# Where y0 is applied in a graph network's attention edges: four ScalarE scalings of a weight block in PSUM instead of one VectorE product of the radial inputs

## The chip, the cores and the metric

One core of a Trainium2 chip runs the whole program in one launch. The metric is the device time of that launch in microseconds (us). The kernel before takes 7580.55 us, the median of three runs (7576.22 to 7588.29).

## The reference

A graph of 6250 nodes (64 scalars and 32 vectors of three components each) and 206,250 edges, sorted by their target, goes through two layers with a normalisation after each. The first layer is graph attention. For every edge it gathers the source's and the target's mapped features, adds them to a message (s, v), and forms a tensor product with the edge's direction (y0, y1), weighted by a linear map of 16 radial inputs:

```
w1 = rbf @ W_rbf                       # 224 columns: ss 64, sv 64, vs 32, vv0 32, vv1 32
out_s = [w_ss * s * y0,  w_vv0 * dot(v, y1) / sqrt3]
out_v = [w_sv * s (x) y1,  w_vs * v * y0,  w_vv1 * cross(v, y1) / sqrt2]
```

Only the blocks w_ss (64 columns) and w_vs (32 columns) meet y0, one number per edge. From these products come the attention scores, and, after a gate, a second tensor product with the values. A softmax over the edges of each target and a weighted sum follow; the second layer is a convolution over the same edges.

## The kernel before, in words

The program runs its stages one after the other: input maps, attention edges, softmax, aggregation, output, convolution edges, output. The change lies in the attention edges (`attention_edges`) and in the two functions that lay out its inputs and weights (`lay_inputs`, `lay_pack`).

The stage handles 404 tiles of 512 edges, four rows of 128 edges side by side in the 128 partitions. Each engine has its own program, a function `body(m)`; `loop` calls it once for each m, unrolled by four inside a hardware loop. The engines are coupled by semaphores alone, and each runs its instructions strictly in the order written. In one turn m an engine works on several tiles, each at another point of its way: `t = m + 1` is a tile just coming in, `t = m - 5` one about to leave. So the work is pipelined over some ten turns, and the order of the lines in `body` is the order on the engine.

The steps that matter here, in one turn m:

- **SyncE** loads indices, radial inputs (`rin`, L438, tile m+4), three copies of the edge directions (`y_early` for tile m+3, `y_mid`, `y_late`) and stores the values. `rin` holds 256 columns: 128 of radial inputs (each twice), 128 of y0 and ones.
- **GpSimd** gathers the source and target rows of a tile, four indirect DMAs each (L471, L475).
- **VectorE** forms the first product of tile m. L545, L548, L551 and L554 multiply the radial weights in PSUM (`b_w`) by the message, its vectors, the cross product and the dot product; L554 raises `first_done`. Next come two outer products of tile m-3 (L560), then `rbfy` for tile m+2: L566 multiplies the radial inputs by y0 or by one. L572 to L577 finish the second product of tile m-3; L577 raises `rest_done`, on which TensorE starts its next turn. L582 copies the directions of tile m-2 into PSUM (`yb`) and waits for `yy_kept` of that tile. L589 to L608 belong to tiles m-6 and m-3, L497 opens the next turn, and L535 adds the two gathered rows of the tile to come.
- **TensorE** in one turn: transposes and maps of older tiles, then the transposes of `first` (L616), and near the end the radial weights of tile m+1 (L698, four matmuls into `b_w`). `b_w` is one buffer of two PSUM banks, so L698 waits for `first_done` of tile m.
- **ScalarE** empties what TensorE wrote. Near the end of its turn stand: `keep1(t, 0)` and `keep1(t, 1)` of tile m-1 (L711), `keep_values(t, 1)` of tile m-5 (L730, L731), the copy of |y|^2 into `y_mid` for tile m-2 (L778, raises `yy_kept`), and `keep1(t, 2)` of tile m-1 (L711 again). Earlier in its turn it multiplies the gated values by y0, a scale per partition, in four activations from SBUF to SBUF (L761).

In the input stage ScalarE has two activations of 96x128 from PSUM, L213 with scale and bias operands, L215 with a scale operand.

Of the kernel before, what the change touches and what calls it, by code (L numbers as in the profile page):

```python
# [21 lines left out]
ALU = mybir.AluOpType  # L22
# [5 lines left out]
P = 128  # L28
# [333 lines left out]
def attention_edges(nc, g):  # L362

    w, psum, banks, io = g["w"], g["psum"], g["banks"], g["io"]
    with ExitStack() as ctx:
# [3 lines left out]
        def sem(name):  # L369
# [4 lines left out]
        y_late = [sb(f"y_late{u}", [P, 4, 7]) for u in range(4)]  # L374
        from_src = [sb(f"from_src{u}", [P, 4, C]) for u in range(4)]
        from_dst = [sb(f"from_dst{u}", [P, 4, C]) for u in range(4)]
        rin = [sb(f"rin{u}", [P, 256]) for u in range(4)]
        rbfy = [sb(f"rbfy{u}", [P, P]) for u in range(2)]
        work = [sb(f"work{u}", [P, 4, C + V3]) for u in range(2)]
        diag, plus, plus2 = (sb(x, [P, 4, 3, CV]) for x in ("diag", "plus", "plus2"))  # L380
        first = [sb(f"first{u}", [P, 4, 352]) for u in range(2)]
# [10 lines left out]
        hout = [sb(f"hout{u}", [P, 4, C]) for u in range(4)]  # L392
        first_t = [sb(f"first_t{b}", [P, 512]) for b in range(3)]
        second_t = [[sb(f"second_t{b}", [P, 512]) for b in range(3)], [spare[:, 6432 + 512 * b:6944 + 512 * b] for b in range(3)]]
        idx_in, early_in, mid_in, late_in, rin_in, gathered = ([sem(f"{x}{u}") for u in range(4)] for x in (
            "idx_in", "early_in", "mid_in", "late_in", "rin_in", "gathered"))
        stored = [sem(f"stored{u}") for u in range(4)]
        filled, may_gather = sem("filled"), sem("may_gather")

        ya_done, yb_done, yc_done, summed, spread, outer_done, cross_done, dot_done, first_done = (sem(x) for x in (  # L400
            "ya_done", "yb_done", "yc_done", "summed", "spread", "outer_done", "cross_done", "dot_done", "first_done"))
        gate_done, diag2_done, outer2_done, rest_done, scored_done, logit_done, path2_done, values_done = (sem(x) for x in (
            "gate_done", "diag2_done", "outer2_done", "rest_done", "scored_done", "logit_done", "path2_done", "values_done"))

# [22 lines left out]
        with nc.Block() as block:  # L427
            @block.sync
            def _(sp):
                def body(m):  # L430
                    t = m + 5
                    if t.inside(SUPER):
                        wait(sp, gathered[t.slot4], 128 * t.quarter)
                        sp.dma_start(idx[t.slot4][:, :], io["eidx"][t.n]).then_inc(idx_in[t.slot4], 16)
                    t = m + 4
                    if t.inside(SUPER):
                        wait(sp, spread, t.n - 3)
                        sp.dma_start(rin[t.slot4][:, :], io["rin"][t.n]).then_inc(rin_in[t.slot4], 16)  # L438
                    t = m + 3
                    if t.inside(SUPER):  # L440
                        wait(sp, ya_done, t.n - 3)
                        sp.dma_start(y_early[t.slot4][:, :, :].rearrange("p k j -> p (k j)"), io["ey7"][t.n])\
                            .then_inc(early_in[t.slot4], 16)
                    t = m
                    if t.inside(SUPER):
                        wait(sp, yb_done, t.n - 3)
                        wait(sp, scaled, t.n - 3)
                        sp.dma_start(y_mid[t.slot4][:, :, :].rearrange("p k j -> p (k j)"), io["ey7"][t.n])\
                            .then_inc(mid_in[t.slot4], 16)
                    t = m + -3  # L450
                    if t.inside(SUPER):
                        wait(sp, yc_done, t.n - 3)
                        sp.dma_start(y_late[t.slot4][:, :, :].rearrange("p k j -> p (k j)"), io["ey7"][t.n])\
                            .then_inc(late_in[t.slot4], 16)
                    t = m + -7
                    if t.inside(SUPER):
                        sp.wait_ge(values_done, t.n + 1)
                        sp.dma_start(g["h_dram"][t.n].rearrange("p (k c) -> p k c", k=4), hout[t.slot4][:, :, :])\
                            .then_inc(stored[t.slot4], 16)
                loop(sp, body, -5, SUPER + 7, SUPER, 4)  # L460
                for u in range(4):
                    sp.wait_ge(stored[u], 16 * (SUPER // 4))
# [18 lines left out]
            def _(dve):  # L481
# [9 lines left out]
                def body(m):  # L491
# [46 lines left out]
                    if t.inside(SUPER):  # L538
                        dve.wait_ge(dot_done, 2 * t.n + 1)
                        wait(dve, first_done, t.n)  # L540
                        dve.tensor_tensor(dot[:, :, :], partial[:, :, :], diag[:, :, 2, :], ALU.add).then_inc(dot_done, 1)
                        out = first[t.slot]
                        dve.wait_ge(pe_weights, t.n + 1)
                        wait(dve, pe_turned, 3 * t.n - 3)
                        dve.tensor_tensor(out[:, :, 0:384 - P].rearrange("p k (a c) -> p k a c", c=CS)[:, :, 0:4:3, :],  # L545
                                          b_w[:, :, 0:P].rearrange("p k (a c) -> p k a c", a=2),
                                          work[t.slot][:, :, 0:CS].unsqueeze(2).to_broadcast([P, 4, 2, CS]), ALU.mult)
                        dve.tensor_tensor(comps(out[:, :, 256:352]), b_w[:, :, 192:224].unsqueeze(2).to_broadcast(three),  # L548
                                          comps(work[t.slot][:, :, CS:C]), ALU.mult)
                        dve.wait_ge(cross_done, t.n + 1)  # L550
                        dve.tensor_tensor(comps(out[:, :, 96:192]), b_w[:, :, 160:192].unsqueeze(2).to_broadcast(three),  # L551
                                          comps(work[t.slot][:, :, C:C + V3]), ALU.mult)
                        dve.wait_ge(dot_done, 2 * t.n + 2)
                        dve.tensor_tensor(out[:, :, CS:96], b_w[:, :, P:160], dot[:, :, :], ALU.mult).then_inc(first_done, 1)  # L554
                    t = m + -3
                    if t.inside(SUPER):
                        dve.wait_ge(cross_done, last(t.n + 4, 1))
# [1 line left out]
                        for d, out in ((0, plus2[:, :, :, :]), (1, minus)):  # L559
                            ins = dve.tensor_tensor(out, gated[t.slot4][:, :, 0:3, :], window(yb, d), ALU.mult)  # L560
                        ins.then_inc(outer2_done, 1)
                    t = m + 2
                    if t.inside(SUPER):
                        dve.wait_ge(rin_in[t.slot4], 16 * (t.quarter + 1))
                        wait(dve, pe_weights, t.n - 1)
                        dve.tensor_tensor(rbfy[t.slot][:, :], rin[t.slot4][:, 0:P], rin[t.slot4][:, P:256], ALU.mult)                            .then_inc(spread, 1)  # L566
                    t = m + -3
                    if t.inside(SUPER):
                        rest = second[t.slot]
# [35 lines left out]
                    if t.inside(SUPER):  # L605
                        dve.wait_ge(scored_done, t.n + 1)
                        wait(dve, logit_kept, t.n - 1)
                        dve.tensor_reduce(logit[t.slot][:, :], scored[:, :, :].rearrange("p k (h a) -> p (k h) a", a=18), AX, ALU.add)                            .then_inc(logit_done, 1)  # L608
                loop(dve, body, -2, SUPER + 6, SUPER, 4)

            @block.tensor
            def _(pe):
# [42 lines left out]
                def body(m):  # L655
# [35 lines left out]
                        turn(t, 1)  # L691
                    t = m + 1
                    if t.inside(SUPER):
                        pe.wait_ge(spread, t.n + 1)
                        wait(pe, first_done, t.n)
                        for k in (0, 2, 1, 3):
                            q, at = CS * (k // 2), WY * (k % 2)
                            ins = pe.matmul(b_w[:, k, :], rbfy[t.slot][q:q + CS, :], w("wy")[q:q + CS, at:at + WY], start=True, stop=True)  # L698
                        ins.then_inc(pe_weights, 1)
                    t = m + -1  # L700
                    if t.inside(SUPER):
# [5 lines left out]
            def _(act):  # L707
# [25 lines left out]
                def body(m):  # L733
# [34 lines left out]
                    if t.inside(SUPER):  # L768
                        wait(act, pe_mapped, 2 * t.n)
                        keep1(t, 0)  # L770
                        keep1(t, 1)
                    t = m + -5
                    if t.inside(SUPER):
                        keep_values(t, 1)
# [8 lines left out]
                    if t.inside(SUPER):  # L783
                        act.wait_ge(logit_done, t.n + 1)
                        act.activation(g["alpha"][:, bass.ds(4 * t.n, 4), :].rearrange("p k h -> p (k h)"), logit[t.slot][:, :], ACT.Copy)                            .then_inc(logit_kept, 1)
                loop(act, body, 0, SUPER + 5, SUPER, 4)


def segment_softmax(nc, g):
# [664 lines left out]
def lay_pack(i):  # L1454
# [12 lines left out]
    ss, sv, vs, vv0, vv1 = rbf[:, :64], rbf[:, 64:128], rbf[:, 128:160], rbf[:, 160:192], rbf[:, 192:224]  # L1467
    for lo in (0, 32, 64, 96):
        here = W["wy"][lo:lo + 32, WY * (lo // 32 % 2):WY * (lo // 32 % 2) + WY]
        here[0:16, 0:64], here[0:16, 192:224] = ss, vs  # L1470
        here[16:32, 64:128], here[16:32, 128:160], here[16:32, 160:192] = sv, vv0, vv1
    for name in ("gamma_s", "beta_s"):
        W[name][:CS, 0] = L0[name]
    val, vval = L0["Ws_val"], L0["Wv_val"]
# [40 lines left out]
def lay_inputs(i):  # L1515
# [16 lines left out]
    y7 = y.reshape(SUPER, 4, P, 4)[..., [0, 2, 3, 1, 2, 3, 0]].transpose(0, 2, 1, 3)  # L1532

    rbf = np.pad(np.asarray(i["edge_attr_16"]), ((0, E - EDGES), (0, 0))).reshape(SUPER, 4, P, 16).transpose(0, 1, 3, 2)
    y0 = np.broadcast_to(y[:, :, 0].reshape(SUPER, 4, 1, P), rbf.shape)
    left = np.concatenate([rbf, rbf], 2).reshape(SUPER, P, P)
    right = np.concatenate([y0, np.ones_like(rbf)], 2).reshape(SUPER, P, P)
    query = np.pad(np.asarray(i["edge_attr_64"]), ((0, E - EDGES), (0, 0))).reshape(SUPER, 2, 256, 64)
    query = query.transpose(0, 1, 3, 2).reshape(SUPER, P, 256)
    return dict(  # L1540
        pack=lay_pack(i), x=x, eidx=eidx, dcol=dst.reshape(4 * SUPER, P).T, ey7=y7.reshape(SUPER, P, 28), ey10=ey10, sdst=sdst, dst3=dst3,
        rin=np.concatenate([left, right], 2), yall=y.reshape(4 * SUPER, P, 4).transpose(1, 0, 2),
        query=query)


# [18 lines left out]
```

## Time and profile before

| | before |
|---|---|
| median of 3 runs | 7580.55 us |
| profiled execution, its own time | 7573.3 us |
| its span, first to last instruction | 7571.5 us |
| granted TensorE clock, mean of the span | 0.981 |
| VectorE (DVE) busy | 7331.3 us, 97% |
| TensorE matmuls (PE) busy | 6843.4 us, 90% |
| GpSimd (POOL) busy | 5371.1 us, 71% |
| ScalarE (ACT) busy | 5297.0 us, 70% |
| radial load `ae_rin` | 404 loads of 128 KB |

The page divides the span into 40 equal slices and gives each engine's busy share in tenths: the attention edges are the first 22 or so, with VectorE and TensorE at 9 throughout and ScalarE and GpSimd at 7. In a timeline row the first number is the start, the second the time from start to end; instructions of one engine overlap, so the time from one start to the next (the pitch) is often shorter than the duration. A bracket at the end of a row says how long the engine sat idle before it and what ended the wait. Ends of matmuls are modelled.

### The profile page before, as it was taken

How to read it: one execution, taken by the hardware profiler on the slowest of the kernel's cores; microseconds unless marked ns; L12 is line 12 of the kernel's file. 1: busy time of each engine (PE TensorE's matmuls, PEld its weight loads, DVE VectorE, ACT ScalarE, POOL GpSimd, SP SyncE). 2: the span in 40 equal slices, each digit the busy share in tenths (PEclk: the TensorE clock that was granted, in tenths of full speed). 3: DMA queues.
4: the chain of work that ended last, by engine and by line, in shares of the span. 5: the costliest groups of instructions: out<-in, count | busy, mean ns of one | idle time of the engine just before them, and what ended most of it. 6: DMA issues, size and time to landing. Idle time of an engine off the chain costs nothing. (4 is left out here: it accounts for less than half of the span.)

```text
span 7571.5 us, 205027 instructions
## 1 busy us (share of the span) xinstructions
PE 6843.4 (90%) x48227; PEld 5791.5 (76%) x48227; DVE 7331.3 (97%) x18161; ACT 5297.0 (70%) x18642; POOL 5371.1 (71%) x5500
## 2 busy tenths in 40 slices
PE   5999999999999999999999759987999999999998
PEld 4888888888888888888888758885666666666666
DVE  6999999999999999999999889998999999999998
ACT  3777777777777777777777534436888888888885
POOL 4777777777777777777777436655777777777773
PEclk7999999999999999999999979999999999999999
DMA  4444444444444444444444348753333333333332
GB/s 126 111 113 114 113 114 112 114 112 113 114 112 114 112 114 113 113 113 112 114 112 113 93 143 241 242 164 80 95 96 95 95 95 96 95 95 95 95 96 66
DMA packets 873837, 865.74 MB, mean 114 GB/s; under 512 B 472096, under 2 KB 681376, under 8 KB 873248
## 3 DMA queue, kind: packets, MB, share of 16 engines
q0 software_dynamic: 241920, 413.20, 21.6%
q1 hardware_dynamic: 631264, 447.63, 20.9%
q10 hardware_dynamic: 576, 4.01, 0.1%
q8 instruction: 33, 0.54, 0.0%
q14 instruction: 44, 0.36, 0.0%
HBM read 715.80 MB, written 148.44 MB: 114 GB/s over the span
## 5 line engine op out<-in xcount | busy, mean ns | idle before, releaser
L1240 POOL DMA_INDIRECT agg<-tab_conv,ce_idx x1808 | 1756.3, 971 | 652.7 <-issue 550.2
L475 POOL DMA_INDIRECT ae_from_dst<-tab_dst,ae_idx x1616 | 1635.7, 1012 | 492.3 <-issue 492.3
L471 POOL DMA_INDIRECT ae_from_src<-tab_src,ae_idx x1616 | 1533.8, 949 | 561.3 <-issue 492.1
L1334 PE MATMUL psum<-ce_prod,ce_plain 128*128 128x384 f32 x3616 | 1551.0, 511 | 3.9 <-ACT ce_prod L1310 3.9
L1310 ACT ACTIVATE ce_prod<-ce_raw,ce_y 128x64 f32<-128x64 f32 x5424 | 1465.2, 333 | 0.0
L1336 PEld LDWEIGHTS psum<-ce_prod,ce_plain 128*128 128x128 f32 x3616 | 688.1, 190 | 480.0 <-issue 2.3
L711 ACT ACTIVATE ae_first_t<-psum 128x512 f32<-128x512 f32 (+1 forms) x1212 | 732.2, 604 | 436.6 <-PE psum L616 436.1
L1308 ACT ACTIVATE ce_prod<-ce_raw,ce_y 128x160 f32<-128x160 f32 x1808 | 753.3, 417 | 401.5 <-DVE ce_raw L1259 401.5
L636 PE MATMUL psum<-pack_sb,ae_first_t 128*128 128x200 f32 x3232 | 839.9, 342 | 3.7 <-ACT ae_mapped L724 3.7
L616 PE MATMUL psum<-pack_sb,ae_first 128*128 128x128 f32 (+1 forms) x4848 | 746.4, 277 | 0.0
L625 PE MATMUL psum<-pack_sb,ae_second 128*128 128x128 f32 x3232 | 507.0, 279 | 234.0 <-DVE ae_second L577 208.4
L947 POOL TENSOR_TENSOR ag_exval<-ag_val,ag_wide 128x384 f32<-128x384 f32 x452 | 413.4, 915 | 371.9 <-ACT ag_exval L965 201.0
L1324 PE MATMUL psum<-pack_sb,agg 64*128 64x224 f32 x3616 | 467.3, 376 | 208.2 <-DVE ce_prod L1298 201.1
L1336 PE MATMUL psum<-ce_prod,ce_plain 128*128 128x96 f32 x3616 | 647.0, 261 | 0.0
L1334 PEld LDWEIGHTS psum<-ce_prod,ce_plain 128*128 128x128 f32 x3616 | 547.1, 191 | 129.8 <-issue 129.8
L616 PEld LDWEIGHTS psum<-pack_sb,ae_first 128*128 128x128 f32 (+1 forms) x4848 | 540.6, 141 | 112.7 <-ACT ae_first_t L711 100.9
L1007 PE MATMUL psum<-ag_exval,ag_hot 128*128 128x164 f32 x3616 | 568.8, 312 | 57.1 <-DVE agg L995 43.2
L625 PEld LDWEIGHTS psum<-pack_sb,ae_second 128*128 128x128 f32 x3232 | 361.1, 144 | 333.9 <-issue 292.8
L1263 DVE TENSOR_TENSOR ce_outer<-agg,ce_y 128x1152 f32<-128x1152 f32 x452 | 607.9, 1345 | 0.0
L761 ACT ACTIVATE ae_second<-agg,ae_y_mid 128x192 f32<-128x192 f32 x1616 | 599.4, 449 | 0.0
L1007 PEld LDWEIGHTS psum<-ag_exval,ag_hot 128*128 128x128 f32 x3616 | 512.5, 190 | 113.4 <-DVE agg L995 62.9
L637 PEld LDWEIGHTS psum<-pack_sb,ae_first_t 128*128 128x128 f32 x3232 | 588.0, 191 | 0.0
(220 smaller groups left out, 18357.0 us busy)
## 6 DMA issues: line engine op xcount, KB each, us to landing
ag_val<-h_dram SPq DMA_DIRECT2D x452, 320.0 KB, 3.3
h_dram<-ae_hout SPq DMA_DIRECT2D x404, 320.0 KB, 2.7
agg<-in_query SPq DMA_DIRECT2D x452, 128.0 KB
ae_rin<-in_rin SPq DMA_DIRECT2D x404, 128.0 KB
agg<-tab_conv,ce_idx POOLq DMA_INDIRECT x1808
ae_from_src<-tab_src,ae_idx POOLq DMA_INDIRECT x1616
ae_from_dst<-tab_dst,ae_idx POOLq DMA_INDIRECT x1616
ce_y<-in_ey SPq DMA_DIRECT2D x452, 20.0 KB
```

Source lines behind the costliest of these rows:

```text
L471: pool.indirect_dma_start(from_src[t.slot4][:, k, :], None, g["tab_src"], bass.IndirectOffsetOnAxis(ap=idx[t.slot4][:, k:k + 1], axis=0))\
L475: pool.indirect_dma_start(from_dst[t.slot4][:, k, :], None, g["tab_dst"], bass.IndirectOffsetOnAxis(ap=idx[t.slot4][:, 4 + k:5 + k], axis=0))\
L616: ins = pe.transpose(b_t[(b + 1) % 2][0:rows, P * k:P * k + P], first[t.slot][:, k, lo:lo + rows], w("ident"))
L625: ins = pe.transpose(b_t[b % 2][:, P * k:P * k + P], what, w("ident"))
L636: pe.matmul(b_m[:, i, 0:200], first_t[0][:, edges(2 * half + i)], w("m1_0"), start=True, stop=False)
L711: act.activation(first_t[b][0:rows, :], b_t[(b + 1) % 2][0:rows, :], ACT.Copy).then_inc(kept, 1)
L1007: ins = pe.matmul(banks[t.slot4][:, 0:W], hot[t.slot4][:, k, :], exval[t.slot4][:, k, :], start=(k == 0), stop=(k == 3))
L1240: pool.indirect_dma_start(node[t.slot8][:, k, :], None, g["tab_conv"], bass.IndirectOffsetOnAxis(ap=idx[t.slot8][:, k:k + 1], axis=0))\
L1308: act.activation(prod[t.slot][:, k, 0:160], raw[t.slot][:, k, 0:160], ACT.Identity, scale=y[t.slot8][:, k, 0:1])
L1310: ins = act.activation(prod[t.slot][:, k, 192 + 96 * x:256 + 96 * x], raw[t.slot][:, k, 160:WW], ACT.Identity, scale=y[t.slot8][:, k, x + ...
L1334: pe.matmul(b_a[t.slot4], plain[t.slot4][:, k, :], prod[t.slot][:, k, 96:480], start=(k == 0), stop=False, skip_group_check=True)
L1336: ins = pe.matmul(b_a[t.slot4][:, 96:384].rearrange("p (x c) -> p x c", x=3)[:, :, CS:96], plain[t.slot4][:, k, :], prod[t.slot][:, k, 0:9 ...
```

## The change

y0 no longer enters the radial inputs. `rin` becomes `rbf`, 128 columns instead of 256, and goes from its load straight into TensorE; `rbfy` and VectorE's L566 are gone, with their semaphore `spread`. TensorE's weights come out without y0, their columns in a new order: ss and vs lie together in columns 0 to 95, then sv, vv0, vv1. ScalarE then multiplies those 96 columns by y0, in place in PSUM, one activation for each of the four rows of 128 edges, with y0 from `y_early` as the scale. VectorE's first product waits for that (`y0_applied`) and not for the weights. On ScalarE the new block stands between `keep1(t, 1)` of tile m-1 and `keep_values(t, 1)` of tile m-5. SyncE frees the radial buffer on `pe_weights` and waits for `y0_applied` before it overwrites `y_early`.

The core of the diff:

```diff
@@ SyncE
-                        wait(sp, spread, t.n - 3)
-                        sp.dma_start(rin[t.slot4][:, :], io["rin"][t.n]).then_inc(rin_in[t.slot4], 16)
+                        wait(sp, pe_weights, t.n - 3)
+                        sp.dma_start(rbf[t.slot4][:, :], io["rbf"][t.n]).then_inc(rbf_in[t.slot4], 16)
                     t = m + 3
                     if t.inside(SUPER):
                         wait(sp, ya_done, t.n - 3)
+                        wait(sp, y0_applied, t.n - 3)
@@ VectorE
-                        dve.wait_ge(pe_weights, t.n + 1)
+                        dve.wait_ge(y0_applied, t.n + 1)
...
-                                          b_w[:, :, 0:P].rearrange("p k (a c) -> p k a c", a=2),
+                                          b_w[:, :, 0:192].rearrange("p k (a c) -> p k a c", a=2)[:, :, :, 0:CS],
...
-                    t = m + 2
-                    if t.inside(SUPER):
-                        dve.wait_ge(rin_in[t.slot4], 16 * (t.quarter + 1))
-                        wait(dve, pe_weights, t.n - 1)
-                        dve.tensor_tensor(rbfy[t.slot][:, :], rin[t.slot4][:, 0:P], rin[t.slot4][:, P:256], ALU.mult)                            .then_inc(spread, 1)
...
-                loop(dve, body, -2, SUPER + 6, SUPER, 4)
+                loop(dve, body, -1, SUPER + 6, SUPER, 4)
@@ TensorE
-                        pe.wait_ge(spread, t.n + 1)
+                        pe.wait_ge(rbf_in[t.slot4], 16 * (t.quarter + 1))
                         wait(pe, first_done, t.n)
...
-                            ins = pe.matmul(b_w[:, k, :], rbfy[t.slot][q:q + CS, :], w("wy")[q:q + CS, at:at + WY], start=True, stop=True)
+                            ins = pe.matmul(b_w[:, k, :], rbf[t.slot4][q:q + CS, :], w("wy")[q:q + CS, at:at + WY], start=True, stop=True)
@@ ScalarE
                         keep1(t, 1)
+                    t = m + 1
+                    if t.inside(SUPER):
+                        act.wait_ge(pe_weights, t.n + 1)
+                        act.wait_ge(early_in[t.slot4], 16 * (t.quarter + 1))
+                        for k in range(4):
+                            ins = act.activation(b_w[:, k, 0:96], b_w[:, k, 0:96], ACT.Identity, scale=y_early[t.slot4][:, k, 0:1])
+                        ins.then_inc(y0_applied, 1)
                     t = m + -5
                     if t.inside(SUPER):
                         keep_values(t, 1)
```

## Rows read from the trace of the kernel before

**Rows 1.** The page's engines: busy us, share of the span, instructions.

```profile
PE 6843.4 (90%) x48227; PEld 5791.5 (76%) x48227; DVE 7331.3 (97%) x18161; ACT 5297.0 (70%) x18642; POOL 5371.1 (71%) x5500
```

**Rows 2.** Stretches: busy us (instructions) by engine, granted clock, DMA share, GB/s.

```profile
core 0: us, PE busy (x) PEld busy (x) DVE busy (x) ACT busy (x) POOL busy (x), PEclk, DMA share, GB/s
405.00:4105.00 3700.00, 3487.31 (x28796) 3233.73 (x28794) 3670.64 (x10078) 2662.43 (x8639) 2822.66 (x2880) 1.00 0.43 113
```

**Rows 3.** L554: its stretch (busy us, count, clock, DMA), two rows of the timeline.

```profile
405.00:4105.00 3700.00, 99.85 (x360) 1.00 0.43 113
...
401.60 0.28 DVE L554 TENSOR_TENSOR ae_first<-psum,agg 128x128 f32<-128x128 f32 x1
...
4102.77 0.28 DVE L554 TENSOR_TENSOR ae_first<-psum,agg 128x128 f32<-128x128 f32 x1
```

**Rows 4.** Timeline of one tile: start us, duration us, engine, line, operation.

```profile
2518.86 0.60 PE L616 MATMUL psum<-pack_sb,ae_first 128*128 128x128 f32 x4
...
2519.00 0.28 DVE L554 TENSOR_TENSOR ae_first<-psum,agg 128x128 f32<-128x128 f32 x1
...
2519.39 1.03 PE L698 MATMUL psum<-pack_sb,ae_rbfy 64*128 64x224 f32 x8
2519.50 0.60 ACT L711 ACTIVATE ae_first_t<-psum 128x512 f32<-128x512 f32 x1 [0.55 <-PE psum L616]
...
2519.99 0.38 ACT L730 ACTIVATE ae_values<-psum 128x256 f32<-128x256 f32 x1
2520.12 0.28 DVE L566 TENSOR_TENSOR ae_rbfy<-ae_rin 128x128 f32<-128x128 f32 x1
...
2520.32 0.41 DVE L572 TENSOR_TENSOR ae_halves<-agg 128x256 f32<-128x256 f32 x1
...
2520.41 0.22 ACT L778 ACTIVATE ae_y_mid<-yy 128x4 f32 x1
...
2521.19 0.32 DVE L577 TENSOR_TENSOR ae_second<-ae_halves 128x128 f32<-128x128 f32 x1
2521.43 0.17 DVE L582 COPY psum<-ae_y_mid 128x24 f32<-128x24 f32 x1
...
2521.60 0.56 DVE L589 TENSOR_TENSOR psum<-ae_values,psum 128x384 f32<-128x384 f32 x1
...
2529.20 0.28 DVE L554 TENSOR_TENSOR ae_first<-psum,agg 128x128 f32<-128x128 f32 x1
```

**Rows 5.** Timeline at the end of the stage, where L582 waits.

```profile
4292.23 0.22 ACT L778 ACTIVATE ae_y_mid<-yy 128x4 f32<-128x4 f32 x1
...
4292.49 0.18 DVE L582 COPY psum<-ae_y_mid 128x24 f32<-128x24 f32 x1 [3.58 <-ACT ae_y_mid L778]
...
4292.66 0.56 DVE L589 TENSOR_TENSOR psum<-ae_values,psum 128x384 f32<-128x384 f32 x1
```

**Rows 6.** Timeline of ScalarE: activations in sequence, with and without scale operands.

```profile
63.71 0.45 ACT L213 ACTIVATE ai_feat<-psum,pack_sb 96x128 f32<-96x128 f32 x1 [1.87 <-PE psum L347]
...
64.07 0.35 ACT L215 ACTIVATE ai_feat<-psum,pack_sb 96x128 f32<-96x128 f32 x1
...
2524.07 0.27 ACT L722 ACTIVATE agg<-psum 128x128 f32<-128x128 f32 x1
...
2524.22 0.23 ACT L723 ACTIVATE agg<-psum 128x64 f32<-128x64 f32 x1
...
2526.56 1.48 ACT L761 ACTIVATE ae_second<-agg,ae_y_mid 128x192 f32<-128x192 f32 x4
...
2527.95 0.27 ACT L721 ACTIVATE ae_mapped<-psum 128x144 f32<-128x144 f32 x1
```

**Rows 7.** Timeline of GpSimd: the second and the tenth gather of the stage.

```profile
111.55 0.95 POOL L471 DMA_INDIRECT ae_from_src<-tab_src,ae_idx  x1 [0.30 <-issue]
...
121.55 0.95 POOL L471 DMA_INDIRECT ae_from_src<-tab_src,ae_idx  x1 [0.30 <-issue]
```

**Rows 8.** L589's group, 405 to 4105 us: busy us, mean ns | idle us before.

```profile
L589 DVE TENSOR_TENSOR psum<-ae_values,psum 128x384 f32<-128x384 f32 x359 | 201.9, 562 | 28.5
```

More of the change, by code:

```diff
@@ L376, in attention_edges @@
         from_dst = [sb(f"from_dst{u}", [P, 4, C]) for u in range(4)]
-        rin = [sb(f"rin{u}", [P, 256]) for u in range(4)]
-        rbfy = [sb(f"rbfy{u}", [P, P]) for u in range(2)]
+        rbf = [sb(f"rbf{u}", [P, P]) for u in range(4)]
         work = [sb(f"work{u}", [P, 4, C + V3]) for u in range(2)]
@@ L394, in attention_edges @@
         second_t = [[sb(f"second_t{b}", [P, 512]) for b in range(3)], [spare[:, 6432 + 512 * b:6944 + 512 * b] for b in range(3)]]
-        idx_in, early_in, mid_in, late_in, rin_in, gathered = ([sem(f"{x}{u}") for u in range(4)] for x in (
-            "idx_in", "early_in", "mid_in", "late_in", "rin_in", "gathered"))
+        idx_in, early_in, mid_in, late_in, rbf_in, gathered = ([sem(f"{x}{u}") for u in range(4)] for x in (
+            "idx_in", "early_in", "mid_in", "late_in", "rbf_in", "gathered"))
         stored = [sem(f"stored{u}") for u in range(4)]
         filled, may_gather = sem("filled"), sem("may_gather")
-        ya_done, yb_done, yc_done, summed, spread, outer_done, cross_done, dot_done, first_done = (sem(x) for x in (
-            "ya_done", "yb_done", "yc_done", "summed", "spread", "outer_done", "cross_done", "dot_done", "first_done"))
+        ya_done, yb_done, yc_done, summed, y0_applied, outer_done, cross_done, dot_done, first_done = (sem(x) for x in (
+            "ya_done", "yb_done", "yc_done", "summed", "y0_applied", "outer_done", "cross_done", "dot_done", "first_done"))
         gate_done, diag2_done, outer2_done, rest_done, scored_done, logit_done, path2_done, values_done = (sem(x) for x in (
@@ L542, in body @@
                         out = first[t.slot]
-                        dve.wait_ge(pe_weights, t.n + 1)
+                        dve.wait_ge(y0_applied, t.n + 1)
                         wait(dve, pe_turned, 3 * t.n - 3)
                         dve.tensor_tensor(out[:, :, 0:384 - P].rearrange("p k (a c) -> p k a c", c=CS)[:, :, 0:4:3, :],
-                                          b_w[:, :, 0:P].rearrange("p k (a c) -> p k a c", a=2),
+                                          b_w[:, :, 0:192].rearrange("p k (a c) -> p k a c", a=2)[:, :, :, 0:CS],
                                           work[t.slot][:, :, 0:CS].unsqueeze(2).to_broadcast([P, 4, 2, CS]), ALU.mult)
-                        dve.tensor_tensor(comps(out[:, :, 256:352]), b_w[:, :, 192:224].unsqueeze(2).to_broadcast(three),
+                        dve.tensor_tensor(comps(out[:, :, 256:352]), b_w[:, :, CS:96].unsqueeze(2).to_broadcast(three),
                                           comps(work[t.slot][:, :, CS:C]), ALU.mult)
                         dve.wait_ge(cross_done, t.n + 1)
-                        dve.tensor_tensor(comps(out[:, :, 96:192]), b_w[:, :, 160:192].unsqueeze(2).to_broadcast(three),
+                        dve.tensor_tensor(comps(out[:, :, 96:192]), b_w[:, :, 192:224].unsqueeze(2).to_broadcast(three),
                                           comps(work[t.slot][:, :, C:C + V3]), ALU.mult)
                         dve.wait_ge(dot_done, 2 * t.n + 2)
-                        dve.tensor_tensor(out[:, :, CS:96], b_w[:, :, P:160], dot[:, :, :], ALU.mult).then_inc(first_done, 1)
+                        dve.tensor_tensor(out[:, :, CS:96], b_w[:, :, 160:192], dot[:, :, :], ALU.mult).then_inc(first_done, 1)
                     t = m + -3
@@ L785, in body @@
                         act.activation(g["alpha"][:, bass.ds(4 * t.n, 4), :].rearrange("p k h -> p (k h)"), logit[t.slot][:, :], ACT.Copy)                            .then_inc(logit_kept, 1)
-                loop(act, body, 0, SUPER + 5, SUPER, 4)
+                loop(act, body, -1, SUPER + 5, SUPER, 4)
 def segment_softmax(nc, g):
@@ L1469, in lay_pack @@
         here = W["wy"][lo:lo + 32, WY * (lo // 32 % 2):WY * (lo // 32 % 2) + WY]
-        here[0:16, 0:64], here[0:16, 192:224] = ss, vs
-        here[16:32, 64:128], here[16:32, 128:160], here[16:32, 160:192] = sv, vv0, vv1
+        here[0:16, 0:64], here[0:16, 64:96] = ss, vs
+        here[16:32, 96:160], here[16:32, 160:192], here[16:32, 192:224] = sv, vv0, vv1
     for name in ("gamma_s", "beta_s"):
@@ L1534, in lay_inputs @@
     rbf = np.pad(np.asarray(i["edge_attr_16"]), ((0, E - EDGES), (0, 0))).reshape(SUPER, 4, P, 16).transpose(0, 1, 3, 2)
-    y0 = np.broadcast_to(y[:, :, 0].reshape(SUPER, 4, 1, P), rbf.shape)
     left = np.concatenate([rbf, rbf], 2).reshape(SUPER, P, P)
-    right = np.concatenate([y0, np.ones_like(rbf)], 2).reshape(SUPER, P, P)
     query = np.pad(np.asarray(i["edge_attr_64"]), ((0, E - EDGES), (0, 0))).reshape(SUPER, 2, 256, 64)
@@ L1541, in lay_inputs @@
         pack=lay_pack(i), x=x, eidx=eidx, dcol=dst.reshape(4 * SUPER, P).T, ey7=y7.reshape(SUPER, P, 28), ey10=ey10, sdst=sdst, dst3=dst3,
-        rin=np.concatenate([left, right], 2), yall=y.reshape(4 * SUPER, P, 4).transpose(1, 0, 2),
+        rbf=left, yall=y.reshape(4 * SUPER, P, 4).transpose(1, 0, 2),
         query=query)
```

## The prediction

> **What bounds the kernel now.** First the page's table of engines: VectorE is busy for 7331 of 7571.5 us, ScalarE for 5297 [rows 1]. A mean over the whole kernel hides its stages, so the second view is the table of stretches: of 3700 us in the middle of the attention edges VectorE is busy for 3671, TensorE for 3487, ScalarE for 2662, all at a granted clock of 1.00 [rows 2]. The reader should see that VectorE is full there and ScalarE has a quarter of its time left. The third view gives the length of a tile: the last multiplication of `first` (L554) runs 360 times between its starts at 401.60 and 4102.77 us [rows 3], so one tile takes 3701.17/360 = 10.28 us, and of the 404 tiles nearly all run so. The fourth is the timeline of one tile [rows 4], because a saturated engine is not yet the whole answer: the change puts a new wait into ScalarE's order, and what stands behind it there decides.
>
> **What is removed.** L566, the multiplication of the radial inputs, lasts 0.28 us, but the next VectorE instruction starts 0.20 us after it (2520.12 to 2520.32 in rows 4, L572 at 2520.32). So VectorE's own work shrinks by 0.20 us a tile, 81 us over 404 tiles, if VectorE stays the bound. The radial load halves, and TensorE waits for it in VectorE's place. I cost this at nothing: SyncE issues it three turns ahead of TensorE's use, some 30 us, and L566 shows no idle time before it today [rows 4]. The wait of the scalings for `y_early` is met by a load of two turns before. SyncE's two changed waits (the radial buffer free after the weights, `y_early` free after the scaling of a tile that is already past) are for tiles three back; they too are costed at nothing, since the scaling of a tile ends before VectorE may use its weights. If that cover were gone, the loads behind them in SyncE's queue (`y_mid`, `y_late`) and the store would slip together.
>
> **What is added and where it stands.** Per tile four ScalarE activations over 128x96, from PSUM into the same PSUM, with a scale from SBUF. They do not start when ScalarE is free but when TensorE has written the weights, and TensorE writes them only after VectorE's L554 of the same turn of the loop (one buffer of weights). Behind them in ScalarE's queue stand the second half of the values (L730, L731) and then the copy of |y|^2 into `y_mid` (L778). And VectorE's copy of `yb` (L582), in that same turn of the loop, waits for L778. So a chain comes into being that leaves VectorE and comes back to it: L554, weights, four scalings, L730, L731, L778, L582.
>
> Today that loop isn't closed: L778 runs from 2520.41 to 2520.63 and L582 starts at 2521.43, so 0.80 us to spare, 0.60 once L566 is out of the way [rows 4]. The new chain, step by step:
> - L554 ends at 2519.00+0.28 = 2519.28; TensorE's weights start at 2519.39 and end at 2519.39+1.03 = 2520.42 [rows 4]: 1.14 us.
> - TensorE to ScalarE: the turn L616 ends at 2518.86+0.60 = 2519.46 and its eviction L711 starts at 2519.50 [rows 4]: 0.04 us.
> - Four scalings, from the first start to the start of L730: four times the pitch of one, derived below, 4 x 0.23 = 0.92 us.
> - From L730's start (2519.99) to L778's end (2520.63) [rows 4]: 0.64 us.
> - ScalarE to VectorE: at the end of the stage L582 does wait for L778, whose end is 4292.23+0.22 = 4292.45; L582 starts at 4292.49 [rows 5]: 0.04 us.
> The sum is 2.78 us, and puts L582 at 2519.28+2.78 = 2522.06 where VectorE, without L566, is ready for it at 2521.23: a stall of 0.83 us in every tile, and the 0.20 us saved lies inside it and is worth nothing.
>
> From there VectorE runs on undisturbed: from L582's start at 2521.43 to L554's end at 2529.20+0.28 = 2529.48 are 8.05 us [rows 4]. In this stretch L589 starts 0.17 us after L582, as it does after a true wait [rows 5]. The new tile is a closed cycle of 8.05 + 2.78 = 10.83 us, 0.55 us more than 10.28. The wait applies in the 402 turns in which both L554 and L582 run: 402 x 0.55 = 221 us.
>
> **The pitch of one scaling.** No row has an activation with a scale operand from PSUM into PSUM. Nearest: in the input stage L213 reads 128 elements of PSUM with two operands (scale and bias), and L215 follows it 0.36 us later; L722 reads 128 of PSUM with neither, and L723 follows 0.15 us later [rows 6]. Two operands thus cost 0.21, one some 0.10 us; 96 instead of 128 elements save about 0.02 us (L722 at 0.27 against L723, 64 elements, at 0.23 for the whole instruction). 0.15 + 0.10 - 0.02 = 0.23 us. Bounds: not below the pitch without an operand, 0.15 - 0.02 = 0.13 us; not above that of L761, the other activation with a scale in this loop, 192 elements from SBUF: four of them from 2526.56 to the start of L721 at 2527.95, 0.35 us each [rows 6]. With these ends the cycle is 10.43 or 11.30 us and the kernel 60 or 410 us slower. I take 0.23, which is closest to L213 and L215: same source memory, same kind of operand.
>
> The Trainium skill (ScalarE: Activation LUTs, What ACT_TABLE_LOAD costs) prices an activation at 186 ns plus 0.833 ns an element, 93 ns more for each pointer operand, and lets neighbours overlap by 93 ns. By that rule a scaling has a pitch of 266 ns, the four take 1.06 us, and the kernel would come out 58 us later than by my 0.23; L722's 0.15 us at 128 elements in rows 6 is less than the rule's 0.20, so the rows from PSUM decide.
>
> **What could be late next.** TensorE starts a turn on L577's result, ahead of the stalled L582, and has the work before the weights done (L616, 2519.46) 0.18 us after L554's end, 2519.28 [rows 4]. With 0.83 us of stall put between L577 and L554 it is there 0.65 us before L554 ends, so the weights still start on L554. ScalarE's evictions behind L778 move back by about a microsecond, and TensorE's next maps wait for one of them; that 0.65 us is TensorE's cover, and what exceeded it would lengthen the tile. ScalarE itself has room: 2662/360 = 7.40 us a tile [rows 2] and 0.92 more are 77% of 10.83 us. I add no second wait.
>
> **The sum.** The profiled execution took 7573.3 us, span 7571.5; 7573.3 + 221 = 7794. It lies 7.25 us under the median of the runs, 7580.55, and the prediction is made against that median: 7802 us.
>
> **Rivals.** (1) The same wait, but dearer: the scalings run at L761's pitch of 0.35 us, and the cycle is 8.05 + 1.14 + 0.04 + 1.39 + 0.64 + 0.04 = 11.30 us. For it speaks that every activation with a scale in this loop has that pitch; against, that it moves twice the elements and from SBUF. 402 x 1.02 = 410 us: 7990 us. (2) On the other side: the chain does not close, because the whole insertion fits into the 0.60 us that L778 has to spare. Then VectorE alone sets the tile and saves 0.20 us: 7580.55 - 81 = 7500 us. The point of decision: scalings and the wait for the weights together must delay L778 by no more than 0.60 us; the weights end 0.43 us after L730's start of today, and with 0.04 us to ScalarE 0.13 us would remain for four scalings [rows 4], which even the lower bound (0.52) misses. For it speaks only that a modelled TensorE end may be late. Within this rival GpSimd could hold the tile anyway: it issues eight gathers a tile (2880 in 360 tiles, rows 2) and at the start, unhindered, takes 121.55 - 111.55 = 10.00 us for eight [rows 7]; the tile would fall to 10.08 at best, and were the gathers still stretched as now the gain is nil: 7581 us. The Trainium skill (GPSIMD Engine Reference, 1. Specifications) says that GpSimd shares its SBUF interfaces with VectorE and contends with VectorE instructions of two SBUF inputs; L566 is one, and by that rule its removal would let the gathers follow down to the 7500 us. (3) The wait is there, but cheap: a pitch near 0.13 us, 7641 us.
>
> **How the numbers follow.** The forecast holds 0.77; rival 1 0.11; rival 2 0.08, of which 0.05 with the gain and 0.03 held by the gathers; rival 3 0.04. A measurement of this kernel tells about 0.2% (15 us) from no change. Faster: 0.05. Within it: 0.03. Slower: 0.77 + 0.11 + 0.04 = 0.92. The likeliest case has its own range from a pitch of 0.20 (48 us less, 7754) to one of 0.27 (64 us more) with the idle time that L589 shows before it today, 28.5 us in 359 tiles [rows 8], kept in the new tile: 7802 + 64 + 402 x 0.08 = 7898. The range 7745 to 7905 leaves out rivals 1 to 3 for the most part, about 2 in 10.
>
> **What would show it.** In the profile after: VectorE's busy share in the stage falls from 99% to about 93%, and its idle time stands before L582 with L778 as releaser, some 0.8 us in each of about 400 tiles; L554 comes every 10.8 us; four activations with a pitch near 0.23 us stand between the second L711 and L730, the first released by the weights; GpSimd now waits for L535, as it runs ahead. Wrong would be the forecast if L582 shows no idle time (rival 2), if the idle time stands elsewhere (before L545 on VectorE or before L698 on TensorE), or if the clock granted in the stage leaves 1.00.

## The result, and the profile after

| | before | after |
|---|---|---|
| median of 3 runs | 7580.55 us | 7837.64 us (7836.99 to 7840.29) |
| profiled execution, its own time | 7573.3 us | 7836.99 us |
| attention edges: one tile, L554 to L554 | 10.28 us | 10.915 us |
| attention edges: ScalarE's last write of the values (`ae_hout`) starts | 4316.2 us | 4566.2 us |

The change makes the kernel slower: ratio 1.0341, 95% interval 1.0328 to 1.0355. Forecast were 7802 us and a range of 7745 to 7905.

The line numbers shift: L554 keeps its own; the `yb` copy is now L577 (was L582), the product behind it L584 (L589), the weights L693 (L698), the new scalings L772, the values L725 and L726 (L730, L731), the copy of |y|^2 L780 (L778). First the engines of the page, then the 3700 us of [rows 2]:

```profile
PE 6876.0 (88%) x48227; PEld 5789.2 (74%) x48227; DVE 7290.3 (93%) x17757; ACT 5616.2 (72%) x20258; POOL 5381.2 (69%) x5500
```

```profile
405.00:4105.00 3700.00, 3299.63 (x27122) 3040.69 (x27120) 3410.68 (x9154) 2773.81 (x9492) 2660.86 (x2725) 1.00 0.39 101
```

VectorE, full before, is busy 3410.68 of 3700 us, and the clock is the same. The table of waits of the same stretch (us in total, times, longest) says whom it waits for:

```profile
ACT psum L772 <- PE psum L693: 405.7, 339, 1.3
...
DVE psum L577 <- ACT ae_y_mid L780: 265.5, 339, 0.8
...
PE psum L693 <- DVE ae_first L554: 240.9, 339, 0.8
...
POOL ae_from_src L471 <- DVE ae_work L535: 184.2, 186, 1.0
```

Read as a ring: TensorE waits for VectorE's L554, ScalarE for TensorE's weights, VectorE's copy for ScalarE's |y|^2, each in every one of the 339 tiles. The timeline of one tile, as in [rows 4], shows the same in order of time:

```profile
2502.47 0.19 DVE L577 COPY psum<-ae_y_mid 128x24 f32<-128x24 f32 x1 [0.74 <-ACT ae_y_mid L780]
...
2502.75 0.56 DVE L584 TENSOR_TENSOR psum<-ae_values,psum 128x384 f32<-128x384 f32 x1
...
2510.36 0.28 DVE L554 TENSOR_TENSOR ae_first<-psum,agg 128x128 f32<-128x128 f32 x1
...
2510.69 1.03 PE L693 MATMUL psum<-pack_sb,ae_rbf 64*128 64x224 f32 x8 [0.70 <-DVE ae_first L554]
...
2511.77 1.01 ACT L772 ACTIVATE psum<-psum,ae_y_early 128x96 f32<-128x96 f32 x4 [1.14 <-PE psum L693]
...
2512.68 0.40 ACT L725 ACTIVATE ae_values<-psum 128x256 f32<-128x256 f32 x1
...
2513.10 0.24 ACT L780 ACTIVATE ae_y_mid<-yy 128x4 f32 x1
...
2513.37 0.19 DVE L577 COPY psum<-ae_y_mid 128x24 f32<-128x24 f32 x1 [0.75 <-ACT ae_y_mid L780]
```

From L577 to L577: 8.17 us on VectorE up to L554's end (2510.64), then 1.08 to the weights' end, 0.05 to ScalarE, 0.91 for the four scalings, 0.66 to the end of L780, 0.03 to L577: 10.90 us in this tile. The length differs a little over the four turns of the unrolled loop; the mean is 10.915 us.

### The profile page after: what moved, and what is told of

Read it like the earlier page. It is cut to its first block and busy times, and to the rows that moved or that the text cites. A ratio compares the mean times of both kernels' runs of the same rounds, so it can differ in the third digit from the quotient of the medians.

```text
span 7835.2 us, 206738 instructions
## 1 busy us (share of the span) xinstructions
PE 6876.0 (88%) x48227; PEld 5789.2 (74%) x48227; DVE 7290.3 (93%) x17757; ACT 5616.2 (72%) x20258; POOL 5381.2 (69%) x5500
## 5 line engine op out<-in xcount | busy, mean ns | idle before, releaser
L475 POOL DMA_INDIRECT ae_from_dst<-tab_dst,ae_idx x1616 | 1622.0, 1004 | 492.3 <-issue 490.5
L772 ACT ACTIVATE psum<-psum,ae_y_early 128x96 f32<-128x96 f32 x1616 | 406.5, 315 | 519.8 <-PE psum L693 519.8
L949 POOL TENSOR_TENSOR ag_exval<-ag_val,ag_wide 128x384 f32<-128x384 f32 x452 | 438.4, 970 | 392.1 <-DMA ag_val<-h_dram 201.0
L693 PE MATMUL psum<-pack_sb,ae_rbf 64*128 64x224 f32 x3232 | 419.1, 377 | 321.8 <-DVE ae_first L554 314.8
```

The costliest lines, as they stand in the source:

```text
L475: pool.indirect_dma_start(from_dst[t.slot4][:, k, :], None, g["tab_dst"], bass.IndirectOffsetOnAxis(ap=idx[t.slot4][:, 4 + k:5 + k], axis=0))\
```

## The experiments

The theory: the loss is this closed ring, made by where the scalings stand in ScalarE's queue, ahead of L780. Rivals: the scalings' own work on ScalarE or in PSUM costs the time, whatever their place; or the gathers or VectorE's own work do. "Before" below are runs of the kernel before on the same chip.

**e1: the |y|^2 copy ahead of the scalings, all work kept.**

```diff
+                    t = m + -2
+                    if t.inside(SUPER):
+                        act.wait_ge(mid_in[t.slot4], 16 * (t.quarter + 1))
+                        act.activation(y_mid[t.slot4][:, :, 6], g["yy"][:, bass.ds(4 * t.n, 4)], ACT.Copy).then_inc(yy_kept, 1)
                     t = m + 1
                     if t.inside(SUPER):
                         act.wait_ge(pe_weights, t.n + 1)
...
-                    t = m + -2
-                    if t.inside(SUPER):
-                        act.wait_ge(mid_in[t.slot4], 16 * (t.quarter + 1))
-                        act.activation(y_mid[t.slot4][:, :, 6], g["yy"][:, bass.ds(4 * t.n, 4)], ACT.Copy).then_inc(yy_kept, 1)
```

> The changed kernel with one activation moved: ScalarE's copy of |y|^2 into y_mid (the one VectorE's copy of yb waits for) stands ahead of the four scalings instead of behind the values. All work is kept. Theory A (the tile is the closed chain first product, weights, four scalings, values, |y|^2, copy of yb): the wait before the copy of yb is gone, and the tile falls from 10.9 us to what VectorE needs alone, 10.28 - 0.20 = 10.08 us: 7580 - 81 = 7500 us; 7580 us if the gathers hold it at 10.28. Theory B (four more activations and the longer way from the weights to the first product lengthen the tile wherever they stand): stays at 7838 us, with the idle time elsewhere.

Measured: 7508.55 us, ratio to before 0.9904 (0.9885 to 0.9923): faster than both kernels. The timeline of a tile of e1 (here the |y|^2 copy is L770 and the scalings L776):

```profile
2505.64 1.03 PE L693 MATMUL psum<-pack_sb,ae_rbf 64*128 64x224 f32 x8
...
2506.18 0.20 ACT L770 ACTIVATE ae_y_mid<-yy 128x4 f32 x1
...
2506.80 1.01 ACT L776 ACTIVATE psum<-psum,ae_y_early 128x96 f32<-128x96 f32 x4 [0.42 <-PE psum L693]
...
2507.49 0.18 DVE L577 COPY psum<-ae_y_mid 128x24 f32<-128x24 f32 x1
```

The copy L577 has no bracket: |y|^2 was ready 1.11 us earlier. The scalings still wait for the weights, but nobody waits for what stands behind them. The tile is 10.08 us, the 0.20 us less that the removed L566 was said to give in rival 2. So neither the scalings' work nor PSUM costs anything here; their place does.

**e2: no scalings.** ScalarE's block is gone, and SyncE's wait for it:

```diff
-                        dve.wait_ge(y0_applied, t.n + 1)
+                        dve.wait_ge(pe_weights, t.n + 1)
```

> The changed kernel without the four scalings: y0 is left out of the two weight blocks, and VectorE's first product waits for the weights themselves. Theory A: no chain through ScalarE is left, the tile is VectorE's own: 7500 us, so that L566's 0.20 us a tile shows; if GpSimd's gathers had set the tile of the kernel before, 7580 us. Theory B: also near 7500 us; the two theories part at the run with the moved activation.

Measured: 7513.13 us, 0.9917 (0.9899 to 0.9934), a tile of 10.09 us. Work that costs nothing in e1 gives nothing back when it is gone.

**e3 and e4: two scalings in place of four (e3); four more behind the four, over columns 96 to 191, by ones (e4).**

```diff
-                        for k in range(4):
+                        for k in range(2):
```

```diff
+                        for k in range(4):
+                            ins = act.activation(b_w[:, k, 96:192], b_w[:, k, 96:192], ACT.Identity, scale=w("ones")[:, 0:1])
                         ins.then_inc(y0_applied, 1)
```

> The changed kernel with two scalings instead of four: two of the four rows of 128 edges stay without y0. Theory A: each scaling stands in the chain with its pitch of 0.23 us, so the tile shortens by 2 x 0.23 = 0.46 us, 402 x 0.46 = 183 us: 7655 us. Theory B (a fixed price of the new wait, whatever the number of activations behind it): close to 7838 us.

> The changed kernel with eight activations instead of four in that place: four more multiply columns 96 to 191 of the weights by one, from a column of ones. Theory A: 4 x 0.23 us more in the chain, 402 x 0.91 = 366 us: 8204 us. If ScalarE's delay also made TensorE late (its cover was put at 0.65 us), more than that; if ScalarE had spare room in the chain, less.

Measured: 7661.84 us, 1.0112 (1.0091 to 1.0133), and 8210.69 us, 1.0838 (1.0819 to 1.0857); tiles of 10.47 and 11.85 us. VectorE's wait in the stretch 405 to 4105 us, e3 first, then e4:

```profile
DVE psum L577 <- ACT ae_y_mid L780: 108.0, 347, 0.4
```

```profile
DVE psum L577 <- ACT ae_y_mid L782: 530.2, 309, 1.8
```

With two, four and eight the tile grows by 0.22 and 0.23 us a scaling: each lies in the ring with its whole pitch.

**e5: an unused product of 128x128 back in L566's place on VectorE.**

```diff
...
+                    t = m + 2
+                    if t.inside(SUPER):
+                        dve.tensor_tensor(unused[t.slot][:, :], w("ident"), w("ones"), ALU.mult)
```

> The changed kernel with a VectorE product of the old size put back in the old place (128x128, two inputs and an output in SBUF, without waits, its result unused), between the outer products L560 and the halves. Theory A: it runs inside the wait before the copy of yb (0.75 us there), the 0.20 us cost nothing: 7838 us, the wait shorter by 0.20. The rival (VectorE's work adds to the tile in any case): 7838 + 402 x 0.20 = 7918 us.

Measured: 7836.58 us, 1.034 (1.0322 to 1.0357), a tile of 10.917 us. The page's engines and the wait:

```profile
PE 6867.9 (88%) x48227; PEld 5783.2 (74%) x48227; DVE 7368.2 (94%) x18160; ACT 5615.7 (72%) x20258; POOL 5384.0 (69%) x5500
```

```profile
DVE psum L581 <- ACT ae_y_mid L784: 197.6, 339, 0.6
```

Over the whole kernel VectorE works 78 us more, in the 3700 us it waits 68 us less before the copy, and the kernel takes the same time: what the change saves on VectorE lies inside the wait.

**e6: the four waits of L584 moved up to stand ahead of the `yb` copy.** The ring has 8.17 us on VectorE where 8.05 were forecast, and L584 starts 0.28 us after L577 and not 0.17. Between the two, VectorE's sequencer has these (after; ns of one: min/median/max, and from when to when):

```profile
L580 DVEq FUSED_REGOPS  x248: 46/46/46, 406.8 to 3997.7; - x124
```

```profile
L582 DVEq EVENT_SEMAPHORE  x248: 21/21/21, 406.9 to 3997.8; - x124
```

248 in 330 tiles: three of the four turns of the unrolled loop. The idea: they are worked off only after the blocked wait. The kernel before has the same 0.28 us in three turns of four (rows below, with the account of the prediction), so the blocked wait alone can't be their cause.

```diff
+                    t = m + -6
+                    if t.inside(SUPER):
+                        dve.wait_ge(values_kept, 2 * t.n + 2)
+                        dve.wait_ge(yc_done, t.n + 1)
+                        dve.wait_ge(rest_done, last(t.n + 4, 1))
+                        wait(dve, values_done, t.n)
                     t = m + -2
                     if t.inside(SUPER):
                         dve.wait_ge(yy_kept, t.n + 1)
...
-                        dve.wait_ge(values_kept, 2 * t.n + 2)
-                        dve.wait_ge(yc_done, t.n + 1)
-                        dve.wait_ge(rest_done, last(t.n + 4, 1))
-                        wait(dve, values_done, t.n)
```

> The changed kernel with the four waits of VectorE's product of the values (L584) moved ahead of the copy of yb (L577), where VectorE stands still anyway. The forecast counted 0.17 us from the one to the other and the trace shows 0.28. If the 0.11 us are the handling of those waits behind a wait that has just ended, the tile falls by about 0.11: 402 x 0.11 = 44 us, 7794 us. If they are of another origin (the copy itself, the row in PSUM): 7838 us.

Measured: 7845.10 us, 1.0354 (1.0337 to 1.0372). In e6's timeline the product (L586) follows the copy (L583) closely, but the copy comes late after |y|^2 (L782, end 2507.47):

```profile
2507.23 0.24 ACT L782 ACTIVATE ae_y_mid<-yy 128x4 f32 x1
...
2507.70 0.19 DVE L583 COPY psum<-ae_y_mid 128x24 f32<-128x24 f32 x1 [0.94 <-ACT ae_y_mid L782]
...
2507.79 0.55 DVE L586 TENSOR_TENSOR psum<-ae_values,psum 128x384 f32<-128x384 f32 x1
```

So the gap behind the copy is gone, and 0.20 us more stand ahead of it: the time only moved. In e6 the waits still stood right beside the blocked one.

**e9: three of those waits moved ahead of the half sums, well before the blocked wait; `yy_kept` last before the copy.**

```diff
+                    t = m + -6
+                    if t.inside(SUPER):
+                        dve.wait_ge(values_kept, 2 * t.n + 2)
+                        dve.wait_ge(yc_done, t.n + 1)
+                        wait(dve, values_done, t.n)
                     t = m + -3
                     if t.inside(SUPER):
                         rest = second[t.slot]
...
-                        dve.wait_ge(yy_kept, t.n + 1)
                         wait(dve, outer2_done, t.n)
+                        dve.wait_ge(yy_kept, t.n + 1)
...
-                        dve.wait_ge(values_kept, 2 * t.n + 2)
-                        dve.wait_ge(yc_done, t.n + 1)
                         dve.wait_ge(rest_done, last(t.n + 4, 1))
-                        wait(dve, values_done, t.n)
```

> The changed kernel, with three of the four waits of the product after the yb copy (values_kept, yc_done, values_done) moved up ahead of the half sums, where VectorE passes them without a stop, and yy_kept put last of the two waits of the yb copy. The scalings and the |y|^2 copy stay where they are. Theory A: 0.11 us of the 0.28 us between the yb copy and the product is VectorE's queue working off those waits after the blocked one; the closed cycle of 10.915 us falls by 0.11 to about 10.80, 402 x 0.11 = 44 us, 7793 us, and the gap reads 0.17 us. Theory B: as with the waits moved directly ahead of the copy, the time is not given back and only stands elsewhere: 7838 us.

Measured: 7793.28 us, 1.029 (1.0273 to 1.0308): 44 us less than after, a tile of 10.82 us. The timeline of e9:

```profile
2504.65 0.24 ACT L782 ACTIVATE ae_y_mid<-yy 128x4 f32 x1
...
2505.00 0.19 DVE L582 COPY psum<-ae_y_mid 128x24 f32<-128x24 f32 x1 [0.90 <-ACT ae_y_mid L782]
...
2505.09 0.55 DVE L586 TENSOR_TENSOR psum<-ae_values,psum 128x384 f32<-128x384 f32 x1
```

From |y|^2's end (2504.89) to the product's start are 0.20 us; in after 0.30 (2513.34 to 2513.64). The total is theory A's; the split is not: the gap reads 0.09, not 0.17, and 0.11 us stands ahead of the copy. e9 differs from e6 in two more points: `rest_done` stays behind the copy, and `yy_kept` comes last. No run takes the three apart in the ring.

**e7: e1 with those three waits moved up as in e9, the waits of the copy in their old order. e8: e1 with four gathers a tile in place of eight; the target rows are left out.**

```diff
...
-                        dve.tensor_tensor(work[t.slot][:, :, 0:C], from_src[t.slot4][:, :, :], from_dst[t.slot4][:, :, :], ALU.add)\
+                        dve.tensor_tensor(work[t.slot][:, :, 0:C], from_src[t.slot4][:, :, :], from_src[t.slot4][:, :, :], ALU.add)\
```

> The kernel with |y|^2 ahead of the scalings (7509 us), and there three of the four waits of L584 moved up, ahead of the halves. If VectorE alone sets its tile of 10.08 us, up to 0.1 us of it goes, 40 us: 7468 us. If the gathers set it, which land just before VectorE adds them, nothing moves: 7509 us.

> The kernel with |y|^2 ahead of the scalings (7509 us), with four gathers a tile instead of eight: the target rows are not gathered, VectorE adds the source rows to themselves. If gathers set the tile of 10.08 us, it falls to VectorE's own sum of about 10.00 us or below, 402 x 0.08 = 32 us or more: 7477 us. If VectorE sets it, 7509 us.

Measured: e7 7497.77 us, 0.9898 (0.9881 to 0.9914), a tile of 10.07 us, not told apart from e1 (its runs lie between 7495.70 and 7511.48 us, e1's between 7495.68 and 7515.66); e8 7472.44 us, 0.9858 (0.9842 to 0.9875), 10.05 us. Groups of instructions, 405 to 4005 us (busy us, mean ns | idle us before and what ended it), of e7:

```profile
L535 DVE TENSOR_TENSOR ae_work<-ae_from_src,ae_from_dst 128x640 f32<-128x640 f32 x358 | 295.3, 825 | 28.7 <-DMA ae_from_dst<-tab_dst,ae_idx 15.8
...
L586 DVE TENSOR_TENSOR psum<-ae_values,psum 128x384 f32<-128x384 f32 x357 | 200.6, 562 | 0.0
```

The idle time before L586 (28.5 us in e1, as in [rows 8]) is gone, and about as much, 28.7 us, stands before L535, which adds the gathered rows; 15.8 of it are put down to their landing. So the gathers take over, about as e7's second theory had it. Without half of them (e8) the tile is 10.05 us, so in e1 they cost 0.03 us a tile, 13 us; the other 23 of e8's 36 us lie outside the steady run of tiles. Neither theory named that split.

**e10 to e12: the aggregation.** Its code is unchanged, yet in every changed kernel it takes longer. e10 gives the radial load, its buffers and the DRAM input their former sizes; e11 is the kernel before and e12 the one after, traced again.

```diff
-        rbf = [sb(f"rbf{u}", [P, P]) for u in range(4)]
+        rbf = [sb(f"rbf{u}", [P, 256]) for u in range(4)]
+        unused = [sb(f"unused{u}", [P, P]) for u in range(2)]
...
-        rbf=left, yall
+        rbf=np.concatenate([left, np.ones_like(left)], 2), yall
```

> The changed kernel, with the radial load as wide as before the change (256 columns, the right 128 are ones that nothing reads) and two unused buffers of 128 columns, so that the SBUF layout of the stage, the size of the input in DRAM and the bytes loaded are those of the kernel before. For the attention edges every theory expects no change: a tile of 10.915 us. For the aggregation, whose code nobody touched and which takes some 15 us longer in every changed kernel (627 against 611.5 us from the first to the last one-hot matrix): if the placement of data in DRAM or SBUF does it, the stage falls back to 611 us and the kernel comes to about 7822 us; if it has to do with the instruction streams or the phase of the engines, it stays at 627 us and 7838 us.

> The kernel before, unchanged, for a second trace. Its attention edges: a tile of 10.28 us as in the first trace, by every theory. Its aggregation, from the first to the last one-hot matrix: 611.5 us if that time belongs to the program; something between 611 and 627 us, with a GpSimd product nearer to 980 than to 915 ns, if it varies from one execution to the next and the 15 us more of the changed kernels are only the luck of one trace.

> The changed kernel, unchanged, for a second trace. Attention edges: a tile of 10.915 us and a wait of about 265 us before the yb copy in the same stretch, by every theory. Aggregation: 627 us again if the time belongs to the program; anything down to 611 us if it varies from one execution to the next.

Measured: e10 7839.91 us, 1.0352 (1.0335 to 1.037); e11 7576.95 and e12 7835.62 us, one run each. The one-hot matrices `ag_hot` (ns of one; first and last start) of e11, e12 and e10:

```profile
L979 DVE SCALAR_TENSOR_TENSOR ag_hot<-psum,block,ag_col x452: 732/744/753, 4441.2 to 5053.7; 128x512 f32<-128x512 f32 x151
```

```profile
L981 DVE SCALAR_TENSOR_TENSOR ag_hot<-psum,block,ag_col x452: 736/750/754, 4686.9 to 5309.2; 128x512 f32<-128x512 f32 x151
```

```profile
L982 DVE SCALAR_TENSOR_TENSOR ag_hot<-psum,block,ag_col x452: 735/750/753, 4689.6 to 5312.5; 128x512 f32<-128x512 f32 x151
```

612.5, 622.3 and 622.9 us; the first traces gave 611.5 and 626.9, e1 626.4, e2 622.8. So it belongs to the program, 10 to 15 us of it, and comes neither from the scalings (e2 has none) nor from the sizes in DRAM and SBUF (e10). GpSimd's product there takes 914 ns in e11 and 982 in e12 (groups of 4750 to 5000 us), at a granted clock of 1.00 in both. Nor is it the missing VectorE product alone: e5 has one in its place, and its aggregation takes 623.9 us. What else the changed programs have in common wasn't tried, and the cause stays open.

## Why the prediction was right, and where its terms were off

- **The ring**: L554, weights, scalings, values, |y|^2, `yb` copy. It is there in every tile of the trace, and e1 opens it by moving one activation. Forecast 2.78 us; measured 2.78 in the mean of 270 tiles, 2.74 in two turns of four (2.73 in the tile shown) and 2.82 in the other two. That the sum fits so well is in part luck, as two terms were off and cancel. The weights' end came after 1.09, not 1.14 us: TensorE, waiting, starts 0.05 us after L554's end and not 0.11 as in [rows 4]. And ScalarE starts 0.09 us after the weights' end in the mean, 0.05 or 0.13 by turn, not 0.04.
- **TensorE's cover** is in the timeline: 0.70 us idle before the weights, of which 0.05 lie behind L554's end; 0.65 were forecast. One sign of being wrong was therefore badly chosen: idle time before TensorE's weights (240.9 us) follows from the forecast's own cover and doesn't speak against it.
- **The pitch**: 0.91 us for four, 0.23 each, as taken from [rows 6]; e3 and e4 give the same slope. The Trainium skill (ScalarE: Activation LUTs, What ACT_TABLE_LOAD costs) would have had 266 ns; this trace, from PSUM to PSUM, shows less.
- **VectorE's stretch, the mis-sized term**: from the `yb` copy to L554's end 8.05 us were forecast, and the mean of the same tiles is 8.14; in the kernel before it is 8.15. "In this stretch L589 starts 0.17 us after L582, as it does after a true wait [rows 5]" is the sentence that failed, and not because of the new wait. The kernel before shows some 0.28 us in three turns of the unrolled loop out of four, where nothing blocks L582; the tile of [rows 4] is the fourth, and rows 5 lie behind the loop, where it is written out. The two tiles after that of [rows 4], before:

```profile
2531.59 0.18 DVE L582 COPY psum<-ae_y_mid 128x24 f32<-128x24 f32 x1
2531.88 0.56 DVE L589 TENSOR_TENSOR psum<-ae_values,psum 128x384 f32<-128x384 f32 x1
...
2539.48 0.28 DVE L554 TENSOR_TENSOR ae_first<-psum,agg 128x128 f32<-128x128 f32 x1
...
2541.87 0.17 DVE L582 COPY psum<-ae_y_mid 128x24 f32<-128x24 f32 x1
2542.16 0.56 DVE L589 TENSOR_TENSOR psum<-ae_values,psum 128x384 f32<-128x384 f32 x1
```

From 2531.59 to L554's end at 2539.76 are 8.17 us, against 8.05 in [rows 4]. After the change it is the same: some 0.28 us in three turns, and in the fourth 0.18 us and a stretch of 8.06 (2524.34 to 2532.40):

```profile
2524.34 0.19 DVE L577 COPY psum<-ae_y_mid 128x24 f32<-128x24 f32 x1 [0.83 <-ACT ae_y_mid L780]
...
2524.52 0.56 DVE L584 TENSOR_TENSOR psum<-ae_values,psum 128x384 f32<-128x384 f32 x1
...
2532.12 0.28 DVE L554 TENSOR_TENSOR ae_first<-psum,agg 128x128 f32<-128x128 f32 x1
```

That the 0.11 us are the sequencer's register operations and waits is inferred: in e6, e7 and e9 the waits' place moves the time. [rows 8] showed 28.5 us there in 359 tiles; the text carried them as an upper end (0.08 us a tile, nearly all of what was missing) and not in the sum. e9 gives 0.10 us a tile back.

- **The sum**: the tile grew by 0.634 us, not 0.55, the stage by 250.0, not 221. Against the profiled execution's 7573.3 us, 7794 were forecast and 7836.99 came: 29 us from the stage, 14 from behind it, nearly all in the aggregation, which no step looked at.
- **L566's 0.20 us worth nothing, no second wait**: as e5 and the waits show. GpSimd waits for L535, as said, though in 186 of the 339 tiles only; VectorE's share fell to 92%, 93% forecast, and its wait is 0.78 us a tile, 0.83 forecast.
- **Rivals**: 1 and 3 fall by the pitch. Rival 2's tile of 10.08 us is right as a mechanism, but it needs the other order (e1): 7508.55 against its 7500, with the aggregation's longer time in it. The gathers then follow to 10.08 us. The Trainium skill's rule behind that rival (GPSIMD Engine Reference, 1. Specifications) doesn't show in this one product: L475's mean is 1006 ns after, without L566, and 1001 in e5, with a product of two SBUF inputs back in its place and the tile unchanged. It is 1012 before and 962 in e1, where the tile's length changes too, and no run says which of the two moves it.

## What to carry to other kernels

Before an instruction that waits goes into an in-order queue, list what stands behind it and who waits for that: if one of those is the engine that the new wait depends on, the ring's length, where it exceeds the old tile, is the new period, and work saved beside it is worth nothing. Put what others wait for ahead of the new wait: here one activation moved turns 3.4% slower into 1.0% faster. In such a ring, waits that are met anyway cost time next to the one that blocks: moving them right ahead of it gave nothing (e6), moving three of them well ahead gave 44 us (e9). And one tile of an unrolled loop is only one of its turns: look at all of them before a term goes into a sum.

## What the runs showed of the hardware that was not expected

- Waits that are met can still cost VectorE time, and not only beside one that blocks: before the change L589 starts 0.28 us after the unblocked L582 in three turns of four and 0.17 us in the fourth, and e7, which moves three of its waits away, takes the idle time before that product from 28.5 us (e1) to nothing. Beside the blocked wait it is 0.30 us from |y|^2 to the product with the four waits behind the copy, 0.32 with them right ahead of it (e6), and 0.20 with three of them well ahead (e9).
- A stage whose code is unchanged can take 10 to 15 us longer, 2%, in all twelve traces of changed kernels (622 to 627 us against 612), with GpSimd's product at 982 ns in e12 and 914 in e11; the cause is open.
